# Halved softmax minima, corner tiles and a one-tile-per-partition table in a graph-attention and mixture-of-experts kernel

## The chip, the cores and the metric

One core of one Trainium2 chip runs the whole program. The metric is device time in microseconds (us) for one execution. Three runs of the kernel before took 793.07, 793.9 and 795.83 us; the median is 793.9 us. One further execution was recorded by the hardware profiler, and all rows below are of that one.

## What the kernel computes

Input x has 16 batches of 256 nodes (N) by 16 features by 16 time steps. A convolution layer with temporal and spatial attention is added to x, and then a mixture of 8 experts with two experts per token over 4096 tokens of width 256. Cut to what the change touches:

```python
S = einsum('kj,bij->bik', V_s, sigmoid(prod2 + b_s))
S = softmax(S, axis=1)
for k in range(3):
    r = einsum('mn,bmn,bmft->bnft', cheb[k], S, x)
    out = out + einsum('bnft,fo->bnot', r, Theta[k])
tc = conv(relu(out), tw)                 # 3 taps along time, padded by 1
y = relu(einsum('bnft,of->bnot', x, rw) + rb + tc + tb)
# layer norm of y over its channels, added to x
# tokens: layer norm, router logits, top 2 of 8, softmax of the two
# each expert: w1 (256x1024), exact gelu, w2, residual, layer norm, gate
```

## The kernel before, in words

The program has four stretches.

**The opening** (0 to 49 us) loads x and works out the temporal attention of all 16 batches at once. TensorE also runs identity matmuls there (`keep_busy`, L366 to L369), whose results nobody reads.

**The steps** (49 to 350 us) are a software pipeline over batches. `steps` (L240) calls `step(f)` for f from -1 to 17: f of -1 to 2 written out, 3 to 14 in a loop of two steps a turn, 15 to 17 written out. In a step four batches are in work (`batches`, L251): a = f+1 (the factors `lr` and the argument `sig` of the spatial attention), f (logits L447, softmax, weights `z` by `theta` L424, transposed softmax L468, graph convolution `gconv` L530), k = f-1 (temporal convolution `y` L457 to L459, its layer norm, the sum with x: `finish_x1`, L963), and d = f-2 (token layer norm L1012, transposes L478, router L493, top 2, places in the expert buffer). A batch that is out of range is None, and its part is left out.

The order on each engine is the order of the text; semaphores join them. On TensorE: logits, y, theta, softmax transposes (after DVE's `prob`, s_p), token transposes (after DVE's L1012, s_tn), mean L485, router L493, factors L503, variance L513, product L524 (after ScalarE's two copies L702 and L703, s_lrc), graph convolution L530, transposed rstd L543, ranks L554 and L555. On VectorE (DVE), at the head of a step: `bn_stats` of the new x (L974, the last link of the step before), maximum of the logits (L988), times -0.5 (L991), links 3 and 4 of the placing and of `finish_x1` (L956 to L980), reciprocal L1002, scaling of prob L1005, token norm L1012. L1012 waits for POOL's power (L1242), which waits for L980. At the end of a step DVE runs a chain of 13 short links with a drain before each (L1053 to L1061), a Newton rsqrt for y beside the top-2 choice. On ScalarE: relu of the convolution L674, exponentials L678 (one per half of the nodes, with a sum each), relu of y L683, `z` copies L667, token copy L688, normalisation of the next batch L628, square L697, copies L702 and L703, tanh L708, and the upper bf16 halves of four weight pieces (L662). POOL makes the lower halves (L1227) and scatters token rows by indirect DMA (L1234).

The y matmuls take full 128x128 stationary tiles: rwB, twD, and twA or twB, which carry one tap across the edge of the 8 time steps that a tile holds. twA is nonzero only for rows of the first and columns of the last 16, twB the other way.

**The passage** (350 to 370 us). After the last routing, TensorE counts the tokens per expert (L551); SP and ScalarE write 4 pad tiles each behind the experts' rows (`pad_tile`, L280); DVE works out from the counts, for each of NT = 39 tiles, its first row and its expert (L1083 to L1132), in arrays of 39 x 16 numbers on every partition; SP reads the first rows of four tiles into registers (L334), waits for all weights, pads and scatters (L335 to L337), and loads the first rows (L339 to L347). TensorE transposes tile 0 (L577), ScalarE and DVE split it into two bf16 parts (L729, L1138), and before the first matmuls TensorE transposes tile 1 into the same PSUM bank (L586).

**The tiles** (370 to 789 us): 39 tiles of 256 or 128 rows, each with 48 matmuls of a 128x256 bf16 product in the first layer (L596, three products per block for the split) and 48 in the second (L613), gelu on ScalarE, the subtraction and the layer norm on DVE, and an adding scatter by POOL.

## Time and profile before

| | |
|---|---|
| median of 3 runs | 793.9 us (793.07 to 795.83) |
| profiled execution, its own time | 791.3 us |
| its span, first to last instruction | 789.4 us |
| mean granted TensorE clock | 0.967 |
| busy share: TensorE, its weight loads, DVE, ScalarE, POOL | 89%, 76%, 71%, 53%, 40% |
| clock in 40 slices of the span, tenths of full speed | 9999999999999999955999999999999999999997 |

A line of the timeline reads: start in us from the span's start, duration in us, engine, line of the kernel, operation, output and input tiles, shape, count, and in brackets the idle time of the engine before it with what ended that. PE is TensorE. An fp32 matmul leaves two records, so that a count of 8 stands for 4 matmuls. A matmul's end is modelled and includes the time in which its result leaves the array, which the next matmul overlaps. The chain of waits lists, in order of time, the pieces of work that led to the last instruction: start, duration, what. A granted clock of 1.00 is 2.4 GHz, and 0.50 is 1.2 GHz.

### The profile page before, as it was taken

What the parts mean: (1) busy time and instruction counts of PE and PEld (TensorE: products, weight loads), DVE (VectorE), ACT (ScalarE), POOL (GpSimd) and SP (SyncE); (2) the same over time, 40 slices, a digit from 0 to 9 for tenths busy, and PEclk for the clock granted to TensorE, in tenths of its full rate; (3) what the DMA queues carried; (4) which work ended last, traced back from release to release, by engine and by line L of the source; (5) the groups of instructions that cost most, each with busy time, mean ns of one, the idle gap of its engine ahead of it and who ended that gap; (6) DMA issues with size and microseconds to landing.
All of it is one profiled execution on the core that took longest, in us unless ns stands there. A gap on an engine that the chain in (4) does not pass through costs nothing.

```text
span 789.4 us, 20681 instructions
## 1 busy us (share of the span) xinstructions
PE 703.4 (89%) x5851; PEld 600.2 (76%) x5852; DVE 556.8 (71%) x1910; ACT 422.0 (53%) x1099; POOL 316.2 (40%) x316
## 2 busy tenths in 40 slices
PE   0789999999999999623999999999999999999982
PEld 0677877887888878512889888888888988888662
DVE  6844677777777777653677777777777777787643
ACT  5335555565565555302755665556665556655550
POOL 6202244566554545641033343343433434333423
PEclk9999999999999999955999999999999999999997
DMA  9101233333332323335645556445554564454542
GB/s 328 45 27 54 67 96 108 93 101 121 121 109 95 107 93 95 99 110 160 76 73 85 95 83 78 85 85 89 88 83 77 85 88 89 80 80 83 84 78 25
DMA packets 59593, 73.44 MB, mean 93 GB/s; under 512 B 4961, under 2 KB 48993, under 8 KB 59425
## 3 DMA queue, kind: packets, MB, share of 16 engines
q1 hardware_dynamic: 45072, 53.77, 28.8%
q0 software_dynamic: 13392, 18.10, 13.1%
q10 hardware_dynamic: 1088, 1.07, 0.4%
q8 instruction: 21, 0.34, 0.2%
q14 instruction: 20, 0.16, 0.1%
HBM read 48.24 MB, written 24.68 MB: 92 GB/s over the span
## 4 chain that ended last, share of the span: by engine, by line
PE 75%; DVE 7%; DMA 5%; issue 5%; ACT 4%; POOL 2%; DVEq 1%; SPq 0%; ACTq 0%; POOLq 0%
PE bank L596 22%; PE bank L613 22%; PE bank L530 11%; PE bank L447 3%; PE bank L569 2%; DMA o<-work 2%; PE bank L431 2%; PE bank L457 2%; PE bank L458 2%; PE bank L459 2%; PE bank L524 1%; PE bank L478 1%; PE bank L468 1%; DMA work<-xbuf 1%; DMA wlo_x<-xin 1%
## 5 line engine op out<-in xcount | busy, mean ns | idle before, releaser
L747 ACT ACTIVATE work<-bank,cst 128x256 bf16<-128x256 f32 (+1 forms) x312 | 155.8, 499 | 163.3 <-PE bank L596 163.3
L596 PE MATMUL bank<-wlo_x,whi 128*128 128x256 bf16 (+1 forms) x1248 | 198.0, 266 | 0.3
L613 PE MATMUL bank<-whi,work 128*128 x1136 | 188.2, 273 | 4.1 <-issue 3.4
L596 PE MATMUL bank<-wlo_x 128*128 128x256 bf16 (+1 forms) x624 | 164.2, 265 | 0.0
L613 PE MATMUL bank<-wlo_x,work 128*128 x568 | 154.9, 273 | 0.0
L748 ACT ACTIVATE bank<-bank,cst 128x256 f32<-128x256 f32 (+1 forms) x312 | 149.3, 479 | 0.0
L1150 DVE TENSOR_TENSOR work<-bank,work 128x512 bf16<-128x512 f32 (+1 forms) x156 | 95.5, 639 | 50.6 <-ACT bank L748 50.5
L596 PEld LDWEIGHTS bank<-wlo_x,whi 128*128 x1248 | 114.6, 98 | 18.9 <-issue 1.9
L613 PEld LDWEIGHTS bank<-whi,work 128*128 128x128 bf16 x1136 | 110.2, 98 | 18.5 <-issue 5.9
L1273 POOL TENSOR_TENSOR work<-work,mvh 128x2 f32<-128x2 f32 (+1 forms) x39 | 33.4, 856 | 165.8 <-DVE work L1172 165.8
L530 PE MATMUL bank<-work 128*128 128x256 f32 x384 | 92.4, 392 | 0.0
L530 PEld LDWEIGHTS bank<-work 128*128 128x128 f32 x384 | 71.7, 193 | 13.7 <-ACT work L667 4.0
L1277 POOL DMA_INDIRECT o<-wlo_x,work x36 | 56.5, 1569 | 60.9 <-DVE wlo_x L1183 52.7
L1277 POOL DMA_INDIRECT o<-work x35 | 54.9, 1568 | 55.0 <-DVE work L1183 50.2
L1234 POOL DMA_INDIRECT xbuf<-work x64 | 63.0, 985 | 21.8 <-issue 17.0
L596 PEld LDWEIGHTS bank<-wlo_x 128*128 x624 | 61.2, 98 | 7.1
L1227 POOL TENSOR_TENSOR wlo_x<-work,whi 128x512 f32 (+1 forms) x48 | 54.9, 1158 | 23.7 <-DVE work L1012 20.5
L613 PEld LDWEIGHTS bank<-wlo_x,work 128*128 128x128 bf16 x568 | 55.5, 98 | 6.5
L1242 POOL TENSOR_TENSOR work<-work 128x2 f32<-128x2 f32 x16 | 11.5, 722 | 93.3 <-DVE work L980 93.3
L569 PE MATMUL bank<-cst,work 128*128 128x128 f32 x144 | 23.3, 282 | 20.0 <-DMA work<-xbuf 18.6
L678 ACT ACTIVATE work<-bank,work 128x256 f32<-128x256 f32 x32 | 14.9, 469 | 46.5 <-DVE work L991 46.5
L1166 DVE TENSOR_TENSOR work<-work,bank 128x256 f32<-128x256 f32 x71 | 29.9, 421 | 13.8 <-issue 6.4
(212 smaller groups left out, 1199.0 us busy)
## 6 DMA issues: line engine op xcount, KB each, us to landing
work<-ebc SPq DMA_DIRECT2D x39, 384.0 KB, 6.7
work<-wall SPq DMA_DIRECT2D x48, 256.0 KB, 2.8
work<-xbuf SPq DMA_DIRECT2D x35, 260.0 KB, 6.1
wlo_x<-xin SPq DMA_DIRECT2D x4, 1024.0 KB, 9.4
cst<-wall SPq DMA_DIRECT2D x16, 256.0 KB, 2.9
o<-wlo_x SPq DMA_DIRECT2D x16, 256.0 KB, 2.2
cst<-pack SPq DMA_DIRECT2D x1, 1696.5 KB, 14.0
xbuf<-pad ACTq DMA_DIRECT2D x4, 260.0 KB, 3.9
```

The costliest lines, as they stand in the source:

```text
L530: last = pe.matmul(bank[4][:, h * N:(h + 1) * N], z[:, n % 2, h, n // 2, :], am[:, n // 2, n % 2, :], start=(n == 0), stop=(n == 2 * KC - 1))
L569: last = pe.transpose(bank[4][:, d * TILE + a * P:d * TILE + (a + 1) * P], xrow[q][:, a, d * P:(d + 1) * P], ident)
L596: last = pe.matmul(hp, wt[:, col:col + P], xt[q][:, d, 0:w], start=(n == 0), stop=(n == 5))
L613: last = pe.matmul(bank[6 + a][:, 0:N], ht[p][:, c, a * P:(a + 1) * P], wt[:, col:col + N], start=(n == 0), stop=(n == 3 * FC - 1))
L747: act.activation(hhi[q][:, c, 0:w], hp, ACT.Gelu, bias=b)
L748: last = act.activation(hp, hp, ACT.Gelu, bias=b)
L1150: tt(hlo[q][:, 2 * h:2 * h + 2, 0:ws], bank[h][:].rearrange("p (c k) -> p c k", c=2)[:, :, 0:ws], hhi[q][:, 2 * h:2 * h + 2, 0:ws], ALU.su ...
L1166: tt(r[:, a, :], r[:, a, :], bank[6 + a][:, 0:N], ALU.add).then_inc(s_res, 2 // w)
L1227: pool.tensor_tensor(wlo_f[:, at], stage[j], whi_f[:, at], ALU.subtract).then_inc(s_wlo, 1)
L1234: pool.indirect_dma_start(out=xbuf, out_offset=bass.IndirectOffsetOnAxis(idx[p][:, h, s:s + 1].bitcast(U32), 0), in_=rows[p][:, h, s, :], ...
L1273: pool.tensor_tensor(mrs[:, 0:w], mvv[:, 0:w], mvh[:, 0:w], ALU.pow).then_inc(s_mpw, 1)
L1277: pool.indirect_dma_start(out=out, out_offset=bass.IndirectOffsetOnAxis(gi[p][:, a, 1:2].bitcast(U32), 0), in_=yo[p][:, a, :], in_offset=N ...
```

## The change

In the steps: V_s is scaled by -0.5 once in the opening, the two halves of the logits go to banks 1 and 5, DVE takes a minimum of each half with a semaphore of its own, and ScalarE's exponential starts per half with scale -1. `bn_stats` (`finish_x1(2)`) moves from the end of a step behind the two minima of the next. TensorE waits for the exponentials before theta. The two edge matmuls of y become tiles of 32 rows by 32 columns, the halves of y lie in banks 6 (4 for the last batch) and 0, ScalarE's relu of y is two instructions, and the softmax transposes, which share bank 0, wait for it. The second copy of `lr` moves from ScalarE to DVE, behind the third `multiply`. For the last batch the wait for the finished x moves from y to the mean. In the last step 12 identity matmuls stand before the token transposes (`beyond(f, B + 1)` is never true, as f is None by then).

In the passage: the table is worked out with one tile per partition (22 short DVE instructions), two matmuls turn its two columns into rows, DVE copies them, and 16 identity matmuls follow on TensorE. SP reads a tile's first row just before that tile's load. Tile 1 is transposed into bank 5, straight after tile 0.

```diff
+        def y_bank(k, h):
+            return 0 if h == 1 else 4 if beyond(k, B - 1) else 6
+        def x_bank(s):
+            return 5 if isinstance(s, int) and s == 1 else 4
...
-            firsts = [first_row(t) for t in range(NB)]
+            at = first_row(0)
             sp.wait_ge(s_wlo, 4 * B)
             sp.wait_ge(s_pads, 16 * E)
             sp.wait_ge(s_sc, 64 * B + 32)
-            load_rows(firsts[0], 0)
-            load_rows(firsts[1], 1)
+            load_rows(at, 0)
+            load_rows(first_row(1), 1)
...
-                            last = pe.matmul(bank[1][:, nt * N:(nt + 1) * N], vs[:, jt, nt * P:(nt + 1) * P],
+                            last = pe.matmul(bank[1 if nt == 0 else 5][:, 0:N], vs[:, jt, nt * P:(nt + 1) * P],
                                              sig[:, jt * N:(jt + 1) * N], start=(jt == 0), stop=(jt == 1))
-                    last.then_inc(s_lg, 1)
+                        last.then_inc(s_lg, 1)
                 if k is not None:
                     pe.wait_ge(s_sg, k + 1)
-                    if not first(k):
+                    if not first(k) and not beyond(k, B - 1):
                         pe.wait_ge(s_x1, k)
                     for h in range(2):
-                        yp = bank[6][:, h * N:(h + 1) * N]
+                        yp = bank[y_bank(k, h)][:, 0:N]
                         pe.matmul(yp, rwB, xn[p][:, h, :], start=True, stop=False)
-                        pe.matmul(yp, twD, sg[:, h, :], start=False, stop=False)
-                        last = pe.matmul(yp, twA if h == 0 else twB, sg[:, 1 - h, :], start=False, stop=True)
-                    last.then_inc(s_y, 1)
+                        pe.matmul(yp, twD, sg[:, h, :], start=False, stop=True)
+                    pe.matmul(bank[y_bank(k, 0)][P - 32:P, 0:N], twA[0:32, P - 32:P], sg[0:32, 1, :], start=False, stop=True,
+                              skip_group_check=True)
+                    pe.matmul(bank[y_bank(k, 1)][0:32, 0:N], twB[P - 32:P, 0:32], sg[P - 32:P, 0, :], start=False, stop=True,
+                              skip_group_check=True).then_inc(s_y, 1)
                 if f is not None:
+                    pe.wait_ge(s_ex, f + 1)
                     theta(f, q)
                 if f is not None:
                     pe.wait_ge(s_p, f + 1)
+                    if k is not None:
+                        pe.wait_ge(s_yc, k + 1)
...
-                if f is not None:
-                    pe.wait_ge(s_ex, f + 1)
+                if beyond(f, B + 1) or beyond(d, B - 1):
+                    keep_busy(12)
...
                     pe.wait_ge(s_yc, k + 1)
+                    if beyond(k, B - 1):
+                        pe.wait_ge(s_x1, k)
...
-                    pe.wait_ge(s_lrc, a + 1)
+                    pe.wait_ge(s_lrc, 2 * a + 2)
...
             steps(pe.Fori, step)
+            pe.wait_ge(s_tc, 1)
+            for n in range(2):
+                last = pe.matmul(bank[5][0:1, n * P:(n + 1) * P], tcn[:, 14 * E + n:14 * E + n + 1], ident, start=True, stop=True)
+            last.then_inc(s_tcm, 1)
+            keep_busy(16)
             pe.wait_ge(s_tab, 1)
...
             transpose_rows(0, 0)
+            transpose_rows(1, 0, tr=5)
...
-                    if first(s):
-                        transpose_rows(1, 0)
...
+            act.wait_ge(s_pack, 16)
+            act.activation(const("vs"), const("vs"), ACT.Copy, scale=-0.5)
...
-                    act.wait_ge(s_nm, f + 1)
                     for nt in range(2):
-                        last = act.activation(prob[:, nt, :], bank[1][:, nt * N:(nt + 1) * N], ACT.Exp,
-                                              bias=negmx[:, nt:nt + 1], scale=0.5, accum_out=esum[:, nt:nt + 1])
+                        act.wait_ge(s_nm, 2 * f + nt + 1)
+                        last = act.activation(prob[:, nt, :], bank[1 if nt == 0 else 5][:, 0:N], ACT.Exp,
+                                              bias=negmx[:, nt:nt + 1], scale=-1.0, accum_out=esum[:, nt:nt + 1])
...
-                    act.activation(y.rearrange("p h n -> p (h n)"), bank[6][:], ACT.Relu, bias=biasT).then_inc(s_yc, 1)
+                    for h in range(2):
+                        last = act.activation(y[:, h, :], bank[y_bank(k, h)][:, 0:N], ACT.Relu, bias=biasT)
+                    last.then_inc(s_yc, 1)
...
-                    act.activation(lr[0:3 * T, 0, :], bank[5][0:3 * T, 0:N], ACT.Copy)
-                    act.activation(lr[0:3 * T, 1, :], bank[5][4 * T:7 * T, 0:N], ACT.Copy).then_inc(s_lrc, 1)
+                    act.activation(lr[0:3 * T, 0, :], bank[5][0:3 * T, 0:N], ACT.Copy).then_inc(s_lrc, 1)
...
-                    dve.wait_ge(s_lg, f + 1)
-                    dve.tensor_reduce(negmx, bank[1][:].rearrange("p (n m) -> p n m", n=2), AX, ALU.max)
+                    for nt in range(2):
+                        dve.wait_ge(s_lg, 2 * f + nt + 1)
+                        dve.tensor_reduce(negmx[:, nt:nt + 1], bank[1 if nt == 0 else 5][:, 0:N], AX, ALU.min).then_inc(s_nm, 1)
+                if d is not None:
+                    finish_x1(2, d)
                 dve.drain()
-                if f is not None:
-                    ts(negmx, negmx, -0.5, None, ALU.mult).then_inc(s_nm, 1)
...
                 multiply(2)
+                if a is not None:
+                    dve.wait_ge(s_lr, a + 1)
+                    dve.tensor_copy(lr[0:3 * T, 1, :], bank[5][4 * T:7 * T, 0:N]).then_inc(s_lrc, 1)
...
-                        if k is not None and n > 0:
-                            finish_x1(n, k)
+                        if k is not None and n == 1:
+                            finish_x1(1, k)
...
-            past = tab_c.rearrange("p (i g) -> p i g", g=2 * E)
-            tt(past, const("tiles").unsqueeze(2).broadcast_to(ig), upto_g[:, 1:2 * E + 1].unsqueeze(1).broadcast_to(ig), ALU.is_ge)
...
+            tile = const("tok")[:, 0:1]
+            ts(ti, bank[0][:, 0:E], float(P - 1), None, ALU.add)
...
+            stt(passed[0], end[:, 1:2 * E + 1], tile, jump, ALU.is_le, ALU.mult, accum_out=col[:, 0:1])
+            dve.drain()
+            ts(col[:, 0:1], col[:, 0:1], odd[:, 1:2], float(E * CAP), ALU.add, ALU.min).then_inc(s_tc, 1)
+            dve.wait_ge(s_tcm, 1)
+            dve.tensor_copy(tab[0:1, 0:2 * NT].rearrange("p (k i) -> p k i", k=2),
+                            bank[5][0:1, 0:2 * P].rearrange("p (k i) -> p k i", k=2)[:, :, 0:NT]).then_inc(s_tab, 1)
```

The table's other 19 instructions, of 1 to 128 elements each, are left out here; they stand between the first and the last two shown, with 9 drains.

## Rows read from the trace of the kernel before

**Rows 1.** Chain of waits: one steady step (f = 8) and the start of the next.

```profile
185.28 1.73 PE bank L447 x8
191.63 0.64 PE bank L478 x4
202.46 1.73 PE bank L447 x8
```

**Rows 2.** Timeline of DVE in that step.

```profile
187.29 0.75 DVE L974 BATCH_NORM_STATS2 work<-wlo_x 128x6 f32 x2
187.95 0.67 DVE L988 TENSOR_REDUCE work<-bank 128x2 f32<-128x512 f32 x1
189.46 0.16 DVE L980 TENSOR_SCALAR work<-work 128x2 f32<-128x2 f32 x1
189.96 0.17 DVE L1002 RECIPROCAL work<-work 128x2 f32<-128x2 f32 x1 [0.33 <-ACT work L678]
190.20 0.64 DVE L1005 TENSOR_SCALAR work<-work 128x256 f32<-128x256 f32 x2
190.76 0.73 DVE L1012 TENSOR_SCALAR work<-wlo_x,work 128x256 f32 x2
```

**Rows 3.** Timeline of ScalarE in that step.

```profile
188.91 0.47 ACT L678 ACTIVATE work<-bank,work 128x256 f32<-128x256 f32 x1 [2.99 <-DVE work L991]
189.73 0.20 ACT L678 ACTIVATION_READ_ACCUMULATOR work<-bank,work 128x1 f32 x1
189.89 0.69 ACT L683 ACTIVATE work<-bank,work 128x512 f32<-128x512 f32 x1
```

**Rows 4.** Timeline of POOL in that step.

```profile
189.71 0.72 POOL L1242 TENSOR_TENSOR work<-work 128x2 f32<-128x2 f32 x1 [5.12 <-DVE work L980]
```

**Rows 5.** Timeline of TensorE in that step.

```profile
189.26 0.59 PE L459 MATMUL bank<-work 128*128 128x256 f32 x2
189.78 1.15 PE L431 MATMUL bank<-work 32*128 32x96 f32 x32
190.89 0.66 PE L468 MATMUL bank<-cst,work 128*128 128x128 f32 x4
195.97 0.70 PE L524 MATMUL bank<-work 16*128 16x256 f32 x4
```

**Rows 6.** Timeline of ScalarE in the opening.

```profile
40.82 0.60 ACT L652 ACTIVATE work<-bank 128x512 f32<-128x512 f32 x1 [13.09 <-PE bank L397]
```

**Rows 7.** Timeline of TensorE: the last step and the passage.

```profile
344.11 1.11 PE L478 MATMUL bank<-cst,work 128*128 128x128 f32 x4 [5.84 <-DVE work L1012]
345.91 1.87 PE L493 MATMUL bank<-cst,work 128*128 128x8 f32 x8 [0.69 <-ACT work L688]
366.34 1.09 PE L569 MATMUL bank<-cst,work 128*128 128x128 f32 x4 [16.06 <-DMA work<-xbuf]
368.90 1.11 PE L569 MATMUL bank<-cst,work 128*128 128x128 f32 x4 [1.47 <-DVE wlo_x L1138]
```

**Rows 8.** Timeline of DVE in the passage.

```profile
352.17 0.16 DVE L1083 TENSOR_SCALAR work<-bank 128x8 f32<-128x8 f32 x1
352.99 0.42 DVE L1092 TENSOR_REDUCE work<-work 128x16 f32<-128x256 f32 x1
360.85 0.20 DVE L1132 CAST tab<-tab_f 128x78 int32<-128x78 f32 x1
```

**Rows 9.** Chain of waits: first row load, first matmuls of the tiles, a later tile.

```profile
363.50 2.70 DMA work<-xbuf
370.01 12.91 PE bank L596 x96
388.60 5.24 PE bank L596 x48
```

**Rows 10.** Stretches of the passage; the last three numbers are granted clock, DMA share, GB/s.

```profile
360.50:361.00 0.50, 0.00 (x0) 0.00 (x0) 0.35 (x3) 0.00 (x0) 0.00 (x0) 0.50 0.14 40
374.00:375.00 1.00, 1.00 (x7) 0.70 (x6) 0.69 (x1) 0.27 (x1) 0.00 (x0) 0.57 0.42 67
```

82 lines of the change are left out of this document (33 added, 49 removed).

## The prediction, made before the changed kernel was built

> **What bounds the kernel now.** The page's table of busy shares and its clock string come first: TensorE is busiest, and its clock falls in two slices of forty, at the passage. The chain of waits then gives a steady step [rows 1]: from one logits group to the next 17.18 us pass (202.46 less 185.28), and the token transposes L478 start 6.35 us into the step. 13 steps (f = 3 to 15) have this form. TensorE is nearly always in work there, so the question is which of its starts are waits. Timelines of the single engines answer it. DVE reduces the logits only when `bn_stats` is through, at 187.95, and ends at 188.62 [rows 2]; ScalarE's first exponential waits for it until 188.91 and the last sum is read at 189.93 [rows 3]; DVE, idle for 0.33 us until then, takes the reciprocal at 189.96, scales prob, and starts the token norm L1012 at 190.76, ready at 191.49 [rows 2]. L478 starts 0.14 us later [rows 1]. TensorE alone could have started it at about 191.33, as the four transposes before it begin at 190.89 [rows 5] and follow each other by some 0.11 us (the group of 0.66 less its last record's tail of about 0.2, by four). So the path that sets the step is logits, maximum, exponential, prob, L1012, L478, with TensorE 0.3 us behind it. All of the rest of the step hangs on L478: ScalarE's token copy and normalisation, the square, the variance and DVE's chain of links follow it.
>
> In the passage the chain runs through DVE's table, 352.17 to 361.05 [rows 8], SP's four register reads, the first row load at 363.50, its landing at 366.20 [rows 9], transposes, splits, transposes of tile 1, and the first tile matmul at 370.01. The first 96 of these take 12.91 us, where twice 48 take 10.48 later [rows 9]: the clock is at 1.2 GHz until about 374.6 (0.57 is its mean from 374 to 375) [rows 10].
>
> **The change, part by part.**
>
> *Minima by halves.* Each half has 256 columns. 512 cost 0.67 us [rows 2], and a reduction of 256 elements from SBUF 0.42 [rows 8]; two in a row, overlapping by 0.08 as neighbours on DVE do, bring the first minimum at about 187.7 if they start where `bn_stats` did (187.29). Bounds for one are 0.33 (half of 0.67) and 0.67; I take 0.4. The exponentials run from 187.73 to about 188.75 (0.47, then a pitch of 0.46, then a sum read) instead of 188.91 to 189.93. Moved behind the minima, the two `bn_stats` still end at 188.7, and the links up to L980 stay at 189.46, as the L991 left out pays for its own drain. POOL's queue holds nothing else there; its power still runs from 189.71 to 190.43 [rows 4]. Now the reciprocal can go at 189.54, prob is ready near 190.42, and L1012 waits for POOL instead: 190.46 to 191.19. That is 0.30 us earlier. The wait that takes over is L1012's on the power, and it is late next.
>
> *Corner tiles and bank waits.* TensorE's y falls from 12 records of 0.216 to 8 (end of issue 188.83, which is 189.26 less 0.43) and a corner pair. No such tile is in the trace. Nearest are two 16-row matmuls in different row groups: four records in 0.70 [rows 5], which less a tail of 0.2 is about 0.5 where four full records take 0.87 [rows 1]. Bounds for the pair: 0.22 (all beside each other) and 0.95 (serial, and a change of shape more); I take 0.5. With theta's 1.1 behind it [rows 5], TensorE could start L478 between 190.6 and 191.33, never after 191.33. So the pair's price does not decide: L1012 does. Theta's new wait for the exponentials (188.75) holds nothing, as y ends after 189. The softmax transposes, and all of TensorE's queue behind them, now wait for the relu of y too: two of 0.47 with a pitch of 0.37 after the pair are through at about 190.2 to 190.8, against 0.69 in one piece at 190.58 [rows 3]. prob ends at 190.42, so 0 to 0.3 us more, still inside the 191.33.
>
> The trace shows a change of tile shape once in this place: L431 starts 0.52 us after the last y matmul, against 0.43 between y matmuls [rows 5], so 0.09 us for one change. The Trainium skill, "TensorEngine Tiling (Array Packing)", Key Properties, says that changing the tiling mode drains TensorE, which speaks against two more changes of shape in every step. By the row's 0.09 the sum stays; were each drain as long as a whole array pass, the third rival below would come.
>
> *The lr copy.* It moves to DVE, which has a gap before the variance; L524 starts at 195.97 [rows 5] right after ScalarE's second copy and would gain at most 0.14, until the variance matmuls before it are out. I count 0, because DVE's chain of links, which starts from the variance, ends when the graph convolution does. If the copy came late, the links and all behind them would move by as much: up to 0.1.
>
> *Scaled V_s.* 0.60 us on ScalarE, inside its idle 13.09 us [rows 6]: 0; without that cover 0.6 once.
>
> Sum of the steps: 13 x 0.30 = 3.9 us. Steps 1 and 2 don't wait for L1012 in that way; the pair gives them 0 to 0.43 each, I take 0.4 together. So 4.3 us, with ends of 0 (another wait takes the place) and 15 x 0.45 = 6.7.
>
> *The last steps.* For the last batch y starts about 1 us earlier, but the mean stands behind L478 in TensorE's queue, so 0. The 12 identity matmuls stand in the 5.84 us for which TensorE waits before L478 [rows 7]. At 1.2 GHz a 128-column record costs what a 256-column one costs at 2.4, 0.216, so that 24 records need 5.2 us: they fit with 0.6 to spare. If they bring the clock back, L478 (1.11, elsewhere 0.64 [rows 1]) and the router (1.87) give back 0.5 and about 1.0. I take half, 0.75, between 0 and 1.5.
>
> *Table.* 11 links of about 0.26 us (the drained pitch of small operations), 11 further instructions at 0.08, 0.2 for the two with 128 elements: 4.1 us, then two matmuls of four records at the lower clock (1.1) and a copy (0.3): 5.5 against 8.88. But this gain is capped: pads and scatters still write at 40 GB/s between 360.5 and 361.0 [rows 10], and SP waits for them. The first load can go at about 361.1 instead of 363.50: 2.4 us, whether the table takes 5.5 or 8. Ends: 1.4, if the last completion is reported 1 us after the last bytes, and 2.5. SP's register read for tile 1 now lies between the loads; that load goes some 1 us after the first, and lands before tile 0 is split.
>
> *Tile 1's transposes in bank 5.* From the load's issue to the first tile matmul 6.51 us passed [rows 9]; landing 2.70, transposes 0.64 at full clock or 1.1 at half [rows 1, 7], the two splits with their signals 1.5 and no second 1.11 [rows 7] leave about 4.9 or 5.4. So 1.6 or 1.1; I take 1.6, as TensorE has been in work for some 6 us by then.
>
> *The 16 identity matmuls.* 32 records at 0.216 are 6.9 us at the lower clock, from about 357.2 to 364.1 at worst, beside a landing at 363.8: a cost of 0.3 at most. In the tiles the clock rose 4.6 us after the first matmul (370.01 to 374.6); if it rises as fast here, tile 0 starts at 2.4 GHz and the 96 matmuls take 10.5: 2.4 us less, ends 0 and 2.4.
>
> **Sum:** 4.3 + 0.75 + 2.4 + 1.6 + 2.4 = 11.45 us. The profiled execution's own time, 791.3 us (span 789.4), would become 779.9. It lies 2.6 under the median; the forecast goes from the median: 793.9 less 11.5 is **782.4 us**.
>
> **Rivals.** *First: the steps keep their length*, because the token norm still comes at 190.76: POOL's power or the minima come later than worked out (0.67 per minimum would move L980 by 0.55, and more than the gain is gone). For it: L1012 is released by POOL with only 0.03 to spare; against: all durations but the minimum's are rows. It gives 793.9 - 7.15 = 786.8. *Second: the clock isn't kept.* The identity matmuls end some 2 to 3 us before tile 0 starts, with only 8 transposes between, and the clock fell in the last steps under such sparse work. Then 2.4, 0.5 and 0.75 are lost: 793.9 - 7.8 = 786.1. *Third, slower: the corners stop TensorE.* If each of the four corner records ran alone, with its whole 0.38 (0.59 less 0.216 [rows 5]) and another tail of 0.16, the pair would cost 2.2 us; theta would start at 191.0 and L478 at 192.6, 0.95 late in each of 15 steps: +14.2, less 7.15 of the passage, so 801.0. It decides from a pair of 1.72 us on (188.83 + 1.25 gives the old L478, and 7.15/15 = 0.47 more eats the passage). Against it: theta's 16 matmuls in four row groups take 1.15 us together [rows 5]. *Fourth: nothing adds up*, a change within noise, since each piece saved uncovers the next at once; the pads' cap on the table shows that this happens, but the passage has nothing beside its chain that would take 5 us.
>
> **How the numbers follow.** Chances: forecast with all parts 0.50, first rival 0.17, second 0.22, third 0.05, fourth 0.06. With all ends for gain the time would be 779.2 (6.7 + 1.5 + 2.5 + 1.6 + 2.4 = 14.7); a difference of runs like that between the three shown adds 1.5 below. With the first two rivals at once it is 790.4. The range 777.5 to 789.0 holds the forecast and each of the first two rivals with room for their unknown terms. A measurement here tells 0.3% (2.4 us) from no change; all cases but the third and fourth lie beyond it: faster 0.89, same 0.06, slower 0.05.
>
> **What would show it.** In the changed profile: a steady step of about 16.9 us, L478 at 6.05 after the logits, L1012 released by POOL and not following prob; exponentials some 1.1 us earlier; a corner pair well under 1 us; DVE's table under 6 us but the first load held by the end of the pad writes; the first tile matmul about 2 us after that load's landing, where it was 3.8; the first 96 tile matmuls in 10.5 us at a granted clock of 1.00. A step still of 17.2 us would prove the first part wrong, a clock of 0.50 at the first tile the last one, and a pair of over 1 us would make the corners the thing to explain.

## The result and the profile after

The changed kernel took 791.3 us (median of 20 runs, 782.2 to 796.53); the kernel before, in 20 runs beside it, 793.26 (789.82 to 796.52). The ratio is 0.9959, 95% interval 0.9941 to 0.9976: faster by 0.2 to 0.6%, 2 to 5 us where 11.5 were forecast, and above the range given. Ratios and intervals, here and below, leave out runs over 1.5% above their kernel's fastest (the changed kernel's 794.38, 794.79 and 796.53); the medians of all runs are 2.0 us apart. The profiled execution has a span of 791.2 us and a mean granted clock of 0.961 (before: 789.4 and 0.967). It took 793.09 us, 1.8 above the changed kernel's median, and the one before 791.3, 2.0 below its own, so that the gain doesn't show in these two profiles.

**A steady step.** TensorE's timeline of the step f = 8; "32*32" is the stationary tile's shape, the number in brackets the idle time before and what ended it.

```profile
190.54 1.89 PE L454 MATMUL bank<-work,cst 128*128 128x256 f32 x8
193.81 0.59 PE L465 MATMUL bank<-work 128*128 128x256 f32 x2
194.34 0.40 PE L466 MATMUL bank<-work 32*32 32x256 f32 x1
194.58 0.37 PE L466 MATMUL bank<-work 32*32 32x256 f32 x1
194.89 1.15 PE L438 MATMUL bank<-work 32*128 32x96 f32 x32
196.78 0.66 PE L490 MATMUL bank<-cst,work 128*128 128x128 f32 x4 [0.16 <-DVE work L1034]
201.65 5.02 PE L544 MATMUL bank<-work 128*128 128x256 f32 x22
207.29 1.89 PE L454 MATMUL bank<-work,cst 128*128 128x256 f32 x8
```

From logits to logits 16.75 us pass (17.18 before [rows 1]), and the token transposes start at +6.24. The same view of the kernel before, for its step f = 8, has them at +6.51:

```profile
185.12 1.89 PE L447 MATMUL bank<-work,cst 128*128 128x256 f32 x8
191.63 0.63 PE L478 MATMUL bank<-cst,work 128*128 128x128 f32 x4
```

(The chain of waits in rows 1 lets the logits begin 0.16 later, hence the prediction's 6.35.) So they come 0.27 earlier in the step. The corner pair takes 0.55, from 194.34 to theta's start. DVE's timeline shows what sets the transposes, first in this step, then in f = 7:

```profile
192.64 0.17 DVE L975 CAST work<-work 128x4 int32<-128x4 f32 x1
192.71 0.75 DVE L1010 TENSOR_REDUCE work<-bank 128x1 f32<-128x256 f32 x2
195.99 0.74 DVE L1034 TENSOR_SCALAR work<-wlo_x,work 128x256 f32 x2 [0.18 <-POOL work L1257]
...
175.53 0.17 DVE L975 CAST work<-work 128x4 int32<-128x4 f32 x1
175.94 0.76 DVE L1010 TENSOR_REDUCE work<-bank 128x1 f32<-128x256 f32 x2 [0.25 <-issue]
```

Two minima take 0.75 together, and the token norm L1034 waits for POOL's power, as forecast. But in f = 7 the minima start 0.41 after the cast L975 in place of 0.07: f = 7 opens a turn of the two-step loop. `bn_stats`, which used to fill this place, now lies behind the minima. The odd steps from f = 5 to 13 take 17.10 to 17.16 us (17.12 to 17.14 before, but for f = 13), so from there on all of the gain lies in the even ones.

**The clock.** TensorE's timeline of steps 0 and 1 (theta, the factors, and the graph convolution L544, which took 5.02 above):

```profile
58.00 1.15 PE L438 MATMUL bank<-work 32*128 32x96 f32 x32 [1.12 <-ACT work L698]
60.81 2.05 PE L517 MATMUL bank<-work 128*112 128x256 f32 x4 [1.07 <-ACT work L646]
80.95 6.70 PE L544 MATMUL bank<-work 128*128 128x256 f32 x22
```

And stretches there and near the end (busy time of PE, PEld, DVE, ACT, POOL; then granted clock, DMA share, GB/s):

```profile
59.00:64.60 5.60, 4.01 (x21) 2.06 (x13) 2.31 (x4) 2.98 (x7) 0.41 (x2) 0.64 0.00 0
71.00:76.00 5.00, 5.00 (x46) 3.87 (x48) 1.63 (x5) 2.33 (x7) 0.15 (x1) 1.00 0.38 111
81.00:88.00 7.00, 7.00 (x28) 5.86 (x27) 2.96 (x14) 2.71 (x5) 0.00 (x0) 0.76 0.00 0
...
334.00:336.00 2.00, 1.46 (x7) 1.36 (x7) 0.70 (x2) 0.45 (x1) 2.00 (x3) 0.50 0.00 0
336.00:338.00 2.00, 1.76 (x8) 1.77 (x8) 0.00 (x0) 0.70 (x2) 1.83 (x2) 0.50 0.00 0
```

In step 0 TensorE stands 1.12 and 1.07 us, and the clock falls to 1.2 GHz for part of the stretch (mean 0.64): step 0 takes 16.30 where it took 13.34. In step 1 it falls again inside the graph convolution, which then takes 6.70: I call this a slow group. The profile after has four (f = 0, 1, 4, 15), the one before has one (f = 13). The last two steps:

```profile
332.24 0.66 PE L490 MATMUL bank<-cst,work 128*128 128x128 f32 x4 [2.44 <-DVE work L1034]
333.60 1.86 PE L507 MATMUL bank<-cst,work 128*128 128x8 f32 x8
336.24 1.89 PE L527 MATMUL bank<-cst,work 128*128 128x16 f32 x8 [0.78 <-ACT work L719]
343.26 4.82 PE L376 MATMUL bank<-cst 128*128 128x128 f32 x24
349.25 0.66 PE L490 MATMUL bank<-cst,work 128*128 128x128 f32 x4 [1.17 <-DVE work L1034]
350.60 1.86 PE L507 MATMUL bank<-cst,work 128*128 128x8 f32 x8 [0.69 <-ACT work L710]
```

As y runs earlier, TensorE stands 2.44 us (before: 0.74) before the token transposes of f = 16, and the router and the variance behind them run at 1.2 GHz. The 12 identity matmuls (343.26) bring L490 of the last step from 1.11 [rows 7] to 0.66; the router 0.69 us later is at 1.86 all the same.

**The passage**, in the chain of waits:

```profile
361.55 5.08 DMA xbuf<-work
368.02 3.12 DMA work<-xbuf
371.19 1.12 PE bank L588 x4
372.30 11.65 PE bank L614 x96
```

DVE's table ends at 362.39, 5.5 us after its first link, as forecast. Yet SP's first load goes at 366.85: it waits for the last scatter, which lands 5.08 us after its issue. The second load, behind its own register reads, goes at 368.02 and lands at 371.14; tile 1's transposes wait for it, and they stand in TensorE's queue before the first tile matmul.

The whole against the profile before, in us: first logits 1.63 later (54.89 for 53.26; 53.23 in the changed kernel's second profile, so this comes and goes); steps 0 to 14 0.32 longer; from step 15's logits to the last token transposes 3.19 longer (40.39 for 37.20); from there to the first tile matmul 2.80 shorter (22.90 for 25.70); tiles 0.5 shorter. Sum +1.8, the difference of the two spans. The steps alone had 3.9 us to give; where did they go?

### The profile page after: what moved, and what is told of

It is laid out like the page before. It is cut to its first block, busy times and chain, and to the rows that moved or that the text cites. A ratio compares the mean times of both kernels' runs of the same rounds, so it can differ in the third digit from the quotient of the medians.

```text
span 791.2 us, 20855 instructions
## 1 busy us (share of the span) xinstructions
PE 714.1 (90%) x5911; PEld 605.7 (77%) x5912; DVE 557.0 (70%) x1923; ACT 419.0 (53%) x1100; POOL 316.1 (40%) x316
## 3 DMA queue, kind: packets, MB, share of 16 engines
q10 hardware_dynamic: 1088, 1.07, 0.4%
## 4 chain that ended last, share of the span: by engine, by line
PE 52%; issue 18%; POOL 12%; DMA 7%; DVE 6%; POOLq 1%; DVEq 1%; ACT 1%; SPq 1%; ACTq 0%
PE bank L614 22%; PE bank L631 21%; POOL xbuf L1249 5%; POOL wlo_x L1242 4%; DMA o<-work 3%; PE bank L544 2%; DMA o<-wlo_x,work 2%; PE bank L588 2%; DVE work L1034 2%; POOL work L1257 1%; DMA wlo_x<-xin 1%; PE bank L376 1%; POOL work L1230 1%; PE bank L517 1%; DMA xbuf<-work 1%
## 5 line engine op out<-in xcount | busy, mean ns | idle before, releaser
L614 PE MATMUL bank<-wlo_x,whi 128*128 128x256 bf16 (+1 forms) x1248 | 195.5, 264 | 0.5 <-DVE wlo_x L1153 0.4
L544 PE MATMUL bank<-work 128*128 128x256 f32 x384 | 97.2, 406 | 0.0
L544 PEld LDWEIGHTS bank<-work 128*128 128x128 f32 x384 | 75.0, 202 | 15.5 <-issue 5.3
L1257 POOL TENSOR_TENSOR work<-work 128x2 f32<-128x2 f32 x16 | 11.5, 721 | 97.1 <-DVE work L1001 97.1
L376 PE MATMUL bank<-cst 128*128 128x128 f32 x170 | 26.5, 321 | 21.7 <-DVE work L804 21.7
L376 PEld LDWEIGHTS bank<-cst 128*128 128x128 f32 x170 | 25.2, 234 | 22.6 <-issue 22.5
```

Source lines behind the costliest of these rows:

```text
L376: pe.matmul(bank[0][:, 0:P], ident, ident, start=True, stop=True)
L544: last = pe.matmul(bank[4][:, h * N:(h + 1) * N], z[:, n % 2, h, n // 2, :], am[:, n // 2, n % 2, :], start=(n == 0), stop=(n == 2 * KC - 1))
L614: last = pe.matmul(hp, wt[:, col:col + P], xt[q][:, d, 0:w], start=(n == 0), stop=(n == 5))
```

## The experiments

The profiles are set side by side in this table (us). "Step 0" and "steps" run from logits to logits, of f = 0 and of f = 0 to 14; "slow" counts slow groups among sixteen; "last" is from step 15's logits to the last token transposes, "passage" from there to the first tile matmul; "96" the first 96 tile matmuls; "stand" is explained below; "tiles" from the first tile matmul to the end. Ratios are to the kernel before on the same chip; their intervals stand in the text.

| kernel | ratio | step 0 | steps | slow | last | passage | 96 | stand | tiles |
|---|---|---|---|---|---|---|---|---|---|
| before | 1 | 13.34 | 253.65 | 1 | 37.20 | 25.70 | 12.91 | 0 | 419.6 |
| changed | 0.9959 | 16.30 | 253.97 | 4 | 40.39 | 22.90 | 11.65 | 0 | 419.1 |
| changed, again | 0.9969 | 15.12 | 254.43 | 4 | 37.04 | 22.46 | 12.85 | 4.94 | 429.0 |
| passage only | 0.9957 | 16.17 | 256.43 | 2 | 38.43 | 22.92 | 11.38 | 2.14 | 424.1 |
| steps only | 0.9974 | 16.46 | 255.78 | 4 | 37.04 | 25.67 | 12.84 | 0 | 420.5 |
| full edges | 0.9985 | 16.35 | 251.31 | 2 | 40.95 | 22.77 | 12.94 | 1.19 | 422.3 |
| statistics back | 1.0010 | 13.47 | 251.88 | 4 | 40.66 | 23.07 | 12.88 | 4.01 | 427.0 |
| statistics back, full edges | 0.9973 | 16.46 | 252.17 | 3 | 40.43 | 22.35 | 10.65 | 3.50 | 424.6 |
| filling | 0.9978 | 13.47 | 251.07 | 3 | 39.44 | 23.10 | 10.65 | 5.50 | 424.9 |
| everything | 1.0018 | 13.47 | 249.20 | 1 | 37.87 | 24.08 | 10.65 | 5.22 | 427.2 |
| no identity | 1.0004 | 16.24 | 250.53 | 2 | 40.38 | 24.44 | 12.68 | 0.64 | 421.1 |
| late loads | 0.9978 | 17.84 | 253.77 | 3 | 40.39 | 23.48 | 12.99 | 0 | 422.7 |
| before, late loads | 0.9991 | 14.57 | 254.81 | 1 | 37.22 | 26.30 | 12.42 | 0 | 418.9 |
| everything, late loads | 0.9908 | 13.47 | 250.85 | 3 | 39.49 | 23.55 | 10.65 | 0.43 | 419.4 |
| everything, second time | 0.9993 | 13.47 | 249.21 | 2 | 39.51 | 23.30 | 10.65 | 4.90 | 426.6 |
| everything, late loads, second | 0.9929 | 13.48 | 250.86 | 3 | 39.49 | 23.17 | 10.65 | 0.43 | 419.2 |
| statistics back, full edges, late loads | 0.9977 | 16.45 | 252.35 | 2 | 37.09 | 23.16 | 12.62 | 0 | 421.6 |
| filling, late loads | 0.9873 | 13.47 | 249.40 | 2 | 39.46 | 23.75 | 10.65 | 0.70 | 418.5 |
| before, filling, late loads | 1.0004 | 14.38 | 254.67 | 1 | 38.80 | 25.21 | 12.17 | 0.40 | 420.9 |
| filling, late loads, second | 0.9911 | 13.47 | 249.37 | 2 | 39.46 | 23.00 | 10.65 | 0 | 419.2 |

### Halves of the change

Four kernels on one chip: the changed one again; *passage only*, the kernel before with the new table, SP's new order of reads and loads, and

```diff
+keep_busy(12)
...
+keep_busy(16)
...
+transpose_rows(1, 0, tr=5)
```

*steps only*, which has all the other parts of the change and these not; and *full edges*, the changed kernel without the corners:

```diff
-    pe.matmul(yp, twD, sg[:, h, :], start=False, stop=True)
...
-pe.matmul(bank[y_bank(k, 0)][P - 32:P, 0:N], twA[0:32, P - 32:P], sg[0:32, 1, :], start=False, stop=True,
-pe.matmul(bank[y_bank(k, 1)][0:32, 0:N], twB[P - 32:P, 0:32], sg[P - 32:P, 0, :], start=False, stop=True,
...
+    pe.matmul(yp, twD, sg[:, h, :], start=False, stop=False)
+    last = pe.matmul(yp, twA if h == 0 else twB, sg[:, 1 - h, :], start=False, stop=True)
```

> The changed kernel once more, as the measure for the other three on the same chip. Clock theory (TensorE was given less to do in stretches that were thin already, and its granted clock falls there for a few us): ratio to the kernel before 0.994 to 0.998, and the number of graph-convolution groups that take 6.7 instead of 5.0 us differs from run to run, above that of the kernel before (1 in its profile, 4 in the changed one's). Wait theory (fixed new waits: theta's wait in step 0, the second row load): the same ratio, but the same slow groups in every profile.

> The kernel before with the passage of the change alone: table, identity matmuls (12 and 16), tile 1's transposes in bank 5, SP's order. Both theories: 3.5 to 5 us faster than before (first load 1.3, from load to first tile matmul 1.1, first 96 tile matmuls 1.3, router or token transposes of the last step 0.5, as the changed kernel's profile shows them, with the clock kept to the router's end in the last step but one). If it gives under 2 us, the passage is not where the gain of the whole lies.

> The kernel before with the changes in the steps alone. Clock theory: within 2 us of the kernel before, as 13 x 0.25 us are given back by a slow step 0 and 1 (some 1.4 us each), by further slow graph convolutions (1.7 us each) and by 1.7 us in the last step but one. My forecast's own sum: 4.3 us faster. Wait theory: 2 to 4 us faster, as theta's wait in step 0 costs 1 us at most.

> The changed kernel with the two edge matmuls of y full again (128 rows by 128 columns), all else as changed. Clock theory: TensorE keeps some 0.4 us more work in each step just before the thin stretch, slow graph-convolution groups become fewer (0 to 2 in a profile), the mean granted clock is at least 0.966, and the time is 1 to 3 us under the changed kernel's. Wait theory (corner tiles save what the rows say): equal to the changed kernel within 1 us or up to 2 us slower, as DVE and POOL set the step and the saved 0.4 us was partly hidden.

Measured: 0.9969 (0.9938 to 0.9999), 0.9957 (0.9928 to 0.9987), 0.9974 (0.9947 to 1.0001), 0.9985 (0.9956 to 1.0015). By these ratios each half gives about as much as both, and they don't add; but the intervals are wide, and the twelve runs of passage only have a median of 794.36, 0.8 us under the kernel before's. Full edges have two slow groups for four and are no faster; their steady steps are the same, 16.75 and 17.10, so the corners neither stop TensorE nor help there (in steps 1 and 2 they save 0.31 each: 15.27 and 16.18 where the clock holds, against 15.58 and 16.50). Steps only keeps the shorter steady steps and loses them to four slow groups: 255.78 us for the steps, 2.1 more than before. Over its 12 runs the mean granted clock is 0.956, where the 35 runs of before on that chip have 0.961; within either kernel the time falls by 5 to 6 us per 0.01 of it.

The second profile of the changed kernel showed something new in the chain of waits:

```profile
380.10 0.44 PE bank L588 x4
380.54 4.48 PE bank L631 x41
385.01 4.94 issue
389.95 1.65 PE bank L631 x7
391.61 7.34 PE bank L614 x48
```

Between the 41st and the 42nd matmul of the first tile's second layer TensorE stands for 4.94 us with nothing that it waits for, and then runs at 1.2 GHz until the clock is back (7.34 for 5.24). This is the "stand" of the table. The DMA queues of that moment (386 to 388 us):

```profile
q1 hardware_dynamic: 199, 0.20, 39.3%
q8 instruction: 1, 0.02, 3.1%
```

One packet of an instruction queue moves there, at 387 to 388, some 2 us before the end of the stand. In all eight profiles with a stand of over 1 us such a packet of q8 moves 2.2 to 2.5 us ahead of its end (in passage only, between 387 and 388, and the stand ends at 390.12). In the profile before it moves at 375, and no stand follows. That the packet is TensorE's code is inferred from these times; the profile does not name the engine of q8. The Trainium skill, "Runtime: NRT & Kernel Launch", Instruction fetch mechanics, has each engine's sequencer fetch its code in 16 KiB blocks through a DMA queue of its own while it works on the current one; a queue with single packets of 0.02 MB fits that. The Trainium skill, in the same section, calls the cost of a block boundary mostly hidden. If the packet is TensorE's, it is not hidden here.

### Statistics back, filling

*Statistics back* undoes one move, to test the bare loop edge; the second adds full edges:

```diff
-if d is not None:
-    finish_x1(2, d)
 dve.drain()
...
-if k is not None and n == 1:
-    finish_x1(1, k)
+if k is not None and n > 0:
+    finish_x1(n, k)
```

*Filling* adds identity matmuls where TensorE stood before its clock fell, and lets SyncE read the four first rows ahead of its waits, as it did before the change; *everything* is all of these:

```diff
+if isinstance(f, int) and f == 0:
+    keep_busy(5)
 pe.wait_ge(s_ex, f + 1)
...
+elif beyond(d, B - 2):
+    keep_busy(9, 2)
...
+if isinstance(f, int) and f == 0:
+    keep_busy(5, 6)
 pe.wait_ge(s_xn, a + 1)
...
+if beyond(k, B - 1):
+    keep_busy(18, 2)
 pe.wait_ge(s_rep, k + 1)
...
-keep_busy(16)
+keep_busy(28)
...
-at = first_row(0)
+firsts = [first_row(t) for t in range(NB)]
```

> The changed kernel with the batch statistics (0.75 us of bn_stats) back at the end of each step, where the kernel before had them; everything else is kept. Loop-edge theory: in the changed kernel VectorE's work of the loop's edge lies bare at the start of every odd step (17.10 to 17.16 us against 16.75 of the even ones), because the bn_stats that used to cover it were moved behind it. Then the odd steps fall to 16.75 to 16.90 and the even ones stay at 16.75 to 16.85; over some six turns that is 1.5 to 2.5 us: ratio to the kernel before about 0.994. Rival, the odd steps are longer for another reason (TensorE's own loop edge, or ScalarE's): odd steps stay at 17.1, and the ratio stays near 0.996. Rival, the minima on VectorE bound the step: both kinds of step grow by 0.3 or more, back to 17.1 to 17.2, and the 0.4 us of the even step are lost.

> As the kernel with the batch statistics back, and with the two 128x128 matmuls per step for the edges of the neighbourhood sum in place of the two 32x32 corners (the steps of the kernel with full edges alone were 17.16 and 16.75). If the corners cost or give nothing in a step that keeps its clock, odd and even steps are those of the kernel with the statistics back and corners, within 0.05; if the two corners drain TensorE, steps here are shorter by 0.1 to 0.3. Theory on the clock: with fewer columns the step lies nearer to the point at which the clock falls, so full edges have one slow graph-convolution group (6.7 instead of 5.0 us) less than the corners; step 1 keeps 15.6 us here (17.0 with corners in three of three profiles). Rival, the slow groups fall anywhere: step 1 shows one here too. Ratio expected 0.992 to 0.995 by the first, 0.995 to 0.998 by the second.

> The changed kernel with more identity matmuls where TensorE stood idle ahead of a fall of its clock: ten in the first step (five ahead of theta's wait for the exponentials, five ahead of the norm's), nine ahead of the token transposes of the last-but-one step, eighteen ahead of the router of the last, 28 instead of 16 behind the table; and SyncE reads the four first rows ahead of its waits, not between the loads. Theory: what the fall of the clock costs at these places comes back: step 0 from 16.3 to about 13.5, step 1 from 17.0 to 15.6, the last two steps' router and variance from 1.86 and 1.89 to about 1.05 each, the first 96 tile matmuls from 11.65 (12.85 in the second profile) to about 10.6. Sum 5 to 7 us, ratio to the kernel before 0.988 to 0.992. Rival: the fall comes later instead, in another step, and the sum of the slow groups stays: ratio 0.995 to 0.998. Rival: the filling itself delays the work behind it, where the wait ends before the filling does: ratio 0.998 or more, with the token transposes of the last steps later than now.

> The statistics back at the end of the step, full edges, the further identity matmuls and SyncE's early reads together. If the three act on different stretches, their gains add: steps of 16.75 to 16.9 throughout (2 us), step 0 and 1 without slow groups (3 to 4 us), the last steps and the first tile matmuls at the full clock (3 us): ratio to the kernel before 0.985 to 0.990. If slow groups only move, the ratio is 0.992 to 0.996; if a gain of the steps is taken back by the stretch behind the last step (landing of the scatter), the steps are shorter and the first tile matmul is no earlier behind the last step's logits than in the changed kernel.

Measured: 1.0010 (0.9982 to 1.0039), 0.9973 (0.994 to 1.0006), 0.9978 (0.995 to 1.0007), 1.0018 (0.9994 to 1.0043). In all four the ratio lies above what the theory gave; the stretches came mostly as forecast. With the statistics back, the odd steps fall to 16.91 and the even ones stay at 16.75. DVE's timeline at the head of an odd step there:

```profile
171.56 0.16 DVE L975 CAST work<-work 128x4 int32<-128x4 f32 x1
171.63 0.75 DVE L995 BATCH_NORM_STATS2 work<-wlo_x 128x6 f32 x2
172.29 0.74 DVE L1010 TENSOR_REDUCE work<-bank 128x1 f32<-128x256 f32 x2
175.07 0.73 DVE L1032 TENSOR_SCALAR work<-wlo_x,work 128x256 f32 x2 [0.34 <-POOL work L1255]
```

No idle time ahead of the minima any more, and POOL still sets the token norm: the loop's edge was what the odd steps paid for, 0.2 us each. With full edges added, the steady steps are the same to 0.01, which settles the corners there. Whether they cost clock is open: step 1 has a slow group in four of the nine profiles with the corners and in none of the seven with full edges. With filling, step 0 is 13.47 or 13.48 in all seven profiles of the changed kernel's family that have it (15.1 to 17.8 in eight of the nine of the changed kernel's relatives without), and the first 96 tile matmuls take 10.65. Behind step 1 the slow groups were not fewer, one to three in these seven as in the nine, so those only moved. But the stand is 5.50 and 5.22 us, and the tile stage gives back all that came before: everything reaches its first tile matmul 311.2 us after the first logits, 5.4 earlier than the kernel before, and its span is 2.8 us longer.

### Late loads

The packet moved while SyncE's first loads, 2.6 MB, went through the same DMA engines. Spread out:

```diff
 load_rows(first_row(2), 2)
-load_gb(1, 1)
+sp.wait_ge(s_mm1, FC // 2)
 load_rows(first_row(3), 3)
+load_gb(1, 1)
+sp.wait_ge(s_mm1, FC)
 load_gb(2, 2)
 load_gb(3, 3)
```

*No identity* is the changed kernel with

```diff
-if beyond(f, B + 1) or beyond(d, B - 1):
-    keep_busy(12)
...
-keep_busy(16)
```

> The changed kernel with SyncE's first loads spread out: the fourth tile's rows and the second tile's constants wait until TensorE has done the first tile's first layer, the constants of the third and fourth tile until it has done the second's. So 1.4 of the 2.6 MB that SyncE issues at once at the start of the tile stage come 5 us and more later. Theory of the code load: of the eight profiles with the 16 identity matmuls (or 28) ahead of the tiles, seven show TensorE standing for 1.2 to 5.5 us between two matmuls of the second or third tile group, with nothing that it waits for, and about 2 us ahead of each end of that stand one packet of the instruction queue q8 (16 KB) moves, while the DMA engines are full of those loads; the packet comes late because it stands behind them. Then with the loads spread out that packet moves at 375 to 382, TensorE does not stand still, the stretch from the first tile matmul to the end is 419 to 420 us (424 to 429 in the profiles that show the stall), and the ratio is 0.991 to 0.994. Rival, the stall has nothing to do with the loads (a page that is asked for late): the packet moves some 20 us after the first load as before, and the ratio stays at 0.996 to 0.997. Rival, the later loads hold up a tile: TensorE waits for rows or constants, ratio above 0.998.

> The kernel before with the same spreading of the loads, as a control. Theory of the code load: this kernel's profile has no stall (its q8 packet moves at 375, five microseconds behind the first tile matmul), so the spreading gives it nothing: ratio 0.998 to 1.001. Rival, spreading the loads is worth some microseconds to any kernel (rows of the first two tiles land earlier, ports are free): ratio 0.991 to 0.995 here too, and what it gives the changed kernel says nothing of the stall.

> The kernel with all further edits of the call before (statistics back, full edges, more identity matmuls, early reads) and the loads spread out. Its first tile matmul came 311.2 us behind the first step's logits (before: 316.6, changed kernel: 317.4), and its tile stage took 427.2 us instead of 419.6: 7.6 us were lost there, 5.2 of them in the stall. Theory of the code load: without the stall the tile stage takes 419 to 421 us, so the whole is 785 to 788: ratio 0.989 to 0.993. Rival: the loss is in the tail or in the DMA queues whatever the code load does, ratio 0.998 to 1.002 as without the spreading.

> The changed kernel without the 12 identity matmuls of the last step and without the 16 behind the table; steps, table, second tile's bank are kept. Theory of the code load: the 28 identity matmuls are 56 more TensorE instructions in the code, and in all profiles with them a q8 packet moves at 339 to 343 and the next not before 384; in the two without them one moves at 375. So here the packet moves at 375 or so and there is no stall, but the first 96 tile matmuls take 12.8 to 12.9 us instead of 11.65 or less: what the identity matmuls give (1.2 to 2.3 us) and what they cost by the stall (0 to 8 us) stand against each other, ratio 0.993 to 0.996. Rival, the stall goes with the earlier start of the tile stage, not with the code's length: stall of 2 to 5 us here too, ratio 0.998 to 1.000.

Measured: 0.9978 (0.9952 to 1.0004), 0.9991 (0.9965 to 1.0018), 0.9908 (0.9879 to 0.9937), 1.0004 (0.9978 to 1.003). In everything with late loads the stand is 0.43 and the tile stage 419.4, as the theory of the code load had it, and the loads do nothing for the kernel before. Two misses: the changed kernel alone is no faster with late loads, though it has no stand then (its packet moves at 378); its step 0 took 17.84 and its first 96 matmuls 12.99. And without the identity matmuls the packet moves at 390, not at 375, with a short stand of 0.64, so the 28 identity matmuls by themselves don't decide when the code comes.

### Side by side

> Everything with early loads, a second time, beside the next kernel on the same chip. Theory of the code load (b): TensorE stands still for 3 to 5.5 us in the second pair of tiles again, with a q8 packet about 2 us ahead of its end; the stretch from first tile matmul to the end is 424 to 428 us, ratio 0.998 to 1.003. Rival, the stall comes and goes by chance: no stall in this profile, 419 to 421 us, ratio 0.990 to 0.994.

> Everything with late loads, a second time. Theory of the code load (b): the stall is 0 to 0.5 us, the tile stage 419 to 420 us, ratio 0.989 to 0.993, and 0.007 to 0.011 below the kernel with early loads on this chip. Rival, the difference between the two calls was the chip's: both ratios lie within 0.003 of each other.

> The changed kernel with the further identity matmuls, SyncE's early reads and the late loads; the steps stay as the change made them (corners, statistics moved). If (a) the clock at the ends of the steps and (b) the stall are what was missing, and the step's edits matter little: ratio 0.989 to 0.994, within 0.003 of everything with late loads. If the steps with corners lose their clock more often (3 to 4 slow graph-convolution groups a run against 1 to 3 with full edges): ratio 0.994 to 0.997, and the mean granted clock is lower by 0.002 to 0.004.

> The changed kernel with the statistics back, full edges and late loads, without further filling. If filling is what brings the time back, this stays near the changed kernel, 0.994 to 0.998, with step 0 at 16 us or more and the last two steps' router at half clock. If the stall (b) and the step's edits alone do it: 0.989 to 0.993.

Measured on one chip: 0.9993 (0.9965 to 1.0022), 0.9929 (0.9906 to 0.9952), 0.9873 (0.9836 to 0.9911), 0.9977 (0.9948 to 1.0006). Late loads alone bring everything down by 0.0064, 5.1 us, with the stand going from 4.90 to 0.43: shown. Late loads with the step's edits but no filling give nothing over the change; late loads with filling give the best kernel (0.9873 from six runs). Its chain of waits:

```profile
360.61 2.77 DMA work<-xbuf
...
365.71 10.65 PE bank L624 x96
376.36 0.44 PE bank L598 x4
376.80 5.24 PE bank L641 x48
382.04 5.24 PE bank L624 x48
...
392.95 1.75 PE bank L624 x16
394.70 0.70 issue
```

Its DMA queues from 373 to 374 us show the packet, 8 us behind the first tile matmul; with early loads it moved at 388 to 389, 21 us behind:

```profile
q1 hardware_dynamic: 228, 0.22, 62.9%
q8 instruction: 1, 0.02, 6.2%
```

Is this the change's own gain come to light, or would the kernel before take it too? It got the same identity matmuls and late loads (it reads the first rows early by itself); the five of the first step stand before its wait for s_p:

```diff
+if isinstance(f, int) and f == 0: keep_busy(5, 7)
 pe.wait_ge(s_p, f + 1)
...
+keep_busy(28, 2)
 pe.wait_ge(s_tab, 1)
```

> The kernel before with the same identity matmuls (ten in the first step, 9, 12 and 18 in the last two, 28 behind the last step) and the same late loads; steps, table and the second tile's transposes are its own. If the change's own parts are worth what was forecast once the clock holds (steps some 4 us, table and bank 3 to 4 us), this kernel is 0.995 to 0.999 of the kernel before, and the changed kernel with the same additions 0.008 to 0.011 less. Rival, the gain is the filling's and the loads': 0.987 to 0.992 here as well, within 0.003 of the changed kernel.

> The changed kernel with the further identity matmuls, early reads of the first rows and late loads, beside the kernel before with the same. If the 0.9873 holds on this chip: 0.984 to 0.991, steps of 16.75 and 17.1 with one to three slow graph-convolution groups, first 96 tile matmuls 10.65, no stand over 1 us at the start of the tiles. Rival, that value was a chip's or a run's luck: 0.993 or more.

Measured on one chip: 1.0004 (0.9981 to 1.0027) and 0.9911 (0.9884 to 0.9937). The kernel before takes nothing from it: TensorE stands 8.43 us between its 28 identity matmuls and the first row's transposes, and the first 96 tile matmuls take 12.17. The changed kernel, with its clock and its code seen to, is 0.0093 below it, 7.4 us. That version (785.03 us on one chip, 786.87 on the other, where the kernel before had 794.44 on both) is faster than both kernels of this case.

## Why the prediction was wrong

**Which wait ends the step**: right in the even steps. POOL's power releases the token norm, the minima take 0.75 for both, the corner pair 0.55 where 0.5 was taken. The token transposes come 0.27 earlier where 0.30 was forecast, and the step is 16.75 where 16.88 was: the product starts 4.24 behind the token transposes where it took 4.34, most likely for the `lr` copy on DVE, which the sum had at nothing; no run has that copy alone. The odd steps are 17.10, for the loop edge that the moved `bn_stats` had covered and that the sum took as free. So the first rival was wrong: the token norm did come earlier. The lengths of steps 1 to 14, each taken from a profile where no slow group falls on it, add up to 4.3 us less than before, and the transposes of f = 15 come 0.37 earlier: 4.7 for the 4.3 forecast, in another split (0.35 to 0.84 in steps 1 to 4, 0.4 in the even ones and 0 in the odd ones behind).

**The clock** is the step that failed. The sum took the granted clock of the steps as given; the second rival let it fall at the identity matmuls alone and still had a gain of 7.8 us. In the profile after the steps are 0.32 longer where their undisturbed lengths make them 4.3 shorter, and in the second profile 0.78 longer: a net 4.6 and 5.1 us went to the clock, the largest loss of the sum. The runs show that shorter steps meet a falling clock: two to four slow groups in fifteen of the sixteen profiles with the new steps and one in the other, at some 1.6 us each, where the four with the old steps have one, one, one and two. Every profile with the new steps has one in f = 14 or 15; none with the old steps has. Filling brings step 0 back, and the gain of the whole comes out when the code's stand is gone too (0.9911 beside 1.0004). Step 0, at 16.3 in place of 13.3, cost 3 us in the profile after; but passage only, with the old steps, had 16.17 too, so there the fall also comes without the change.

**"For the last batch y starts about 1 us earlier, but the mean stands behind L478 in TensorE's queue, so 0"**: it stood in the sum at nothing. In the profile after TensorE, done with y, stands 2.44 us, and router and variance behind it take 1.86 and 1.89; with the slow group of f = 15 the last two steps lost 3.19 us, net. The stand alone isn't the cost. In the second profile, with its slow group in f = 14, the same stand is followed by a router at full clock, and the last two steps take 37.04 for 37.20:

```profile
329.35 0.66 PE L490 MATMUL bank<-cst,work 128*128 128x128 f32 x4 [2.44 <-DVE work L1034]
330.71 1.04 PE L507 MATMUL bank<-cst,work 128*128 128x8 f32 x8
```

Of the nine profiles with a stand of 2.1 to 2.4 us here five have a slow router, all of them behind a slow group in f = 15. With the stand filled the router takes 1.04 in seven of seven.

**Identity matmuls in the last step**: L478, now L490, gave back 0.45 of the 0.5, the router nothing in this profile: 0.45 for 0.75. In six of the eight profiles with these 12 and no more the router takes 1.06, which makes it 1.26.

**Table**: its length was right, 5.5, though its terms add up to 3.9 and not 4.1 ahead of the two matmuls. The cap was placed too early. From the last token transposes to the first load 19.39 us became 17.60; 0.45 of that is the faster transposes themselves, so 1.34 was gained where 2.4 was taken and 1.4 was the lower end. Not the bytes per second decide but the landing of the last scatter, 5.1 to 6.9 us after its issue in the chains.

**Tile 1's bank**: 6.51 us from load to first tile matmul became 5.45, 1.06 for 1.6. The wait that took over is the second load, behind its register reads ("lands before tile 0 is split" was wrong). With early reads it is 5.04 to 5.24.

**Sixteen identity matmuls**: 12.91 became 11.65 in one profile and 12.85 in the next: 1.3 or 0 for 2.4 (10.65 to 12.99 in all eight profiles with 16). The second rival was right there. The clock does rise behind the identity matmuls, and falls again about 1 us before the first tile matmul (372.15), as TensorE stands for the loads:

```profile
364.50:371.00 6.50, 3.08 (x26) 2.68 (x25) 0.00 (x0) 0.58 (x1) 0.00 (x0) 1.00 0.41 116
371.20:374.50 3.30, 3.30 (x16) 2.37 (x17) 1.24 (x2) 0.60 (x1) 0.00 (x0) 0.50 0.60 110
```

With 28 and early reads it is 10.65 in seven of seven; with 28 in the kernel before, behind the longer stand, 12.17. (The prediction's 374.6 for the rise before is early: a mean of 0.57 from 374 to 375 puts it near 374.9.)

**The tile stage** stood in no term. In one of the changed kernel's own two profiles and in five of its relatives' TensorE stood for 3.5 to 5.5 us, by the argument above for its code, at the head of the tiles, which then took 424.6 to 429.0 for 419. How often the changed kernel itself loses it is open: late loads did not make it measurably faster.

Third rival: the corners cost what was taken, and a drain per change of shape, as the Trainium skill has it in "TensorEngine Tiling (Array Packing)", Key Properties, is at most a part of the 0.55 us of the pair.

The 790.4 that the prediction gives for its first two rivals together lies near the measured 791.3 by luck, as the first rival's way was not the one taken.

Open stays why the clock falls in f = 14 or 15 with the new steps, and why the code packet's time differs between kernels that differ by a few matmuls.

## What to carry to other kernels

When steps get shorter, the clock may take the time back: look up the granted clock in the stretches next to the one that gets shorter, and fill what falls idle. Before an instruction is moved, ask what it covered where it stood (here 0.2 us of a loop's edge). When a stage starts with megabytes of loads, look for an engine that stands with nothing to wait for while an instruction queue moves a packet: spreading the loads was worth 5 us there, and nothing where no stand was.

## What the runs showed of the hardware

Loads issued in bulk can cost TensorE a stand: 4.90 us with 2.6 MB of them issued at once, 0.43 us with 1.4 MB held back, in the same kernel on the same chip. That its code waits behind them is argued from the packet's time (386.5 and 375.9). The mean granted clock of an execution is no measure across kernels: the kernel before with filling had 0.976 over its runs in place of 0.961 and the same time.
